# Boom block and second router of a two-layer kernel: another order of TensorE's and ScalarE's work for the two batches

### What is the reference?

```python
# third block, last part; then the norm between the blocks
h = _ln(x, ln_boom_g, ln_boom_b)
h = jax.nn.gelu(jnp.einsum('bsd,ed->bse', h, Wb) + bb, approximate=False)
h = jnp.einsum('bse,de->bsd', h, Wu) + bu
return x + h
...
# fourth block: 16 experts, 2 for each token
logits = x_tokens @ router_w + router_b
probs = jax.nn.softmax(logits, axis=-1)
vals, idx = jax.lax.top_k(probs, K)
...
pos = (jnp.cumsum(oh_e, axis=0) * oh_e).sum(axis=1) - 1
...
expert_inputs = jnp.zeros((E, C, d), x.dtype).at[idx_flat, pos_c].add(x_pair)
expert_outputs = jax.vmap(_mlp)(expert_inputs, w_gate, w_up, w_down)
```

### What was edited?

The order of issue changes on three engines; no operation is added or left out. On TensorE the first chunk's up-projections are spread between the four turns, both down-projections of the first batch come ahead of the up-projections of chunk 2, and the turns and logits of the first batch stand among the up-projections of chunk 2. On ScalarE the gelus of chunk 2 move behind the two copies of the turned result, and those of chunk 3 behind the exponential and the copies into `XI`. On VectorE each chunk's `finish` follows its own `begin`.

```diff
--- before.py
+++ after.py
@@ -974,27 +974,36 @@
 
         for c in range(NC):
             turn(4, c, c, lambda t: XS[:, t, :], 4 + c)
-            if c >= 2:
-                boom_up(0, 2 * c - 4)
-                boom_up(0, 2 * c - 3)
-
-        def route1(b):
+            if c >= 1:
+                boom_up(0, c - 1)
+        boom_up(0, 3)
+
+        def turn_result(b):
             for c in (2 * b, 2 * b + 1):
                 turn(5, c, c, lambda t: X[:, t, :], 4 + c)
+
+        def logits1(b):
             for c in (2 * b, 2 * b + 1):
                 logits(5, c, c, rw[:], E1)
 
         pe.wait_ge(in_moe, 16 * 12)
-        for c in range(1, NC):
-            for f in range(4):
-                boom_up(c, f)
-            if c < NC - 1:
-                boom_down(c - 1)
-        route1(0)
-        boom_down(NC - 2)
+        for f in range(4):
+            boom_up(1, f)
+        boom_down(0)
+        boom_down(1)
+        boom_up(2, 0)
+        boom_up(2, 1)
+        turn_result(0)
+        boom_up(2, 2)
+        boom_up(2, 3)
+        logits1(0)
+        for f in range(4):
+            boom_up(3, f)
+        boom_down(2)
         positions(1, 0, E1)
-        boom_down(NC - 1)
-        route1(1)
+        boom_down(3)
+        turn_result(1)
+        logits1(1)
 
         def up1(j, x, n, w):
 
@@ -1304,19 +1313,21 @@
             act.wait_ge(prob_sub, b + 1)
             act.activation(Lb[:, t, :], La[:, t, :], ACT.Exp).then_inc(prob_exp, 1)
 
-        for c in range(3):
+        for c in range(2):
             gelu(c)
         for b in range(NB):
             pair = (2 * b, 2 * b + 1)
             for c in pair:
                 deviation(c)
-            if b == 0:
-                gelu(3)
             for c in pair:
                 turned(5, c, c, xt, bank0=4)
+            if b == 0:
+                gelu(2)
             prob(b)
             for c in pair:
                 rows_of(X, c)
+            if b == 0:
+                gelu(3)
         act.sem_inc(xe_taken, 2)
         act.sem_inc(ye_taken, 2)
         for j in range(2 * NC):
@@ -1727,8 +1738,8 @@
 
 
         norm(X, X, tok_ready, lambda c: add_chunk(X, X, 4 * NC + c, c, 4 + c), False,
-             lambda begin, finish: [(begin, 0), (begin, 1), (finish, 0), (finish, 1), (choose1, 0),
-                                    (begin, 2), (begin, 3), (finish, 2), (finish, 3), (choose1, 1)])
+             lambda begin, finish: [(begin, 0), (finish, 0), (begin, 1), (finish, 1), (choose1, 0),
+                                    (begin, 2), (finish, 2), (begin, 3), (finish, 3), (choose1, 1)])
 
         chain(dve.tensor_tensor(top[:, 4, :], top[:, 0, :], top[:, 2, :], ALU.add))
         chain(dve.tensor_scalar(top[:, 4, :], top[:, 4, :], 1e-9, None, ALU.add))
```

### Where does the old version spend its time?

How to read it: one execution, slowest core, us unless ns; L and a number is a source line. 1 busy time by engine, 2 the same in 40 slices (tenths; PEclk the granted TensorE clock), 3 DMA queues, 4 the chain that set the end, 5 groups by cost and what they waited for, 6 DMA issues and landing times.

```text
span 1207.7 us, 22752 instructions
## 1 busy us (share of the span) xinstructions
PE 1020.4 (84%) x8232; PEld 436.4 (36%) x8233; DVE 913.9 (76%) x1420; ACT 783.3 (65%) x1563; POOL 210.8 (17%) x207
## 2 busy tenths in 40 slices
PE   6599989999999999999999975479997455868990
PEld 3222222222222222222222224346665433735660
DVE  5899989999999999999999957445554677463334
ACT  2269979999999999999999973134443543421333
POOL 7210000000000000000000002712222250073662
PEclk9679999999999999999999996589999686878995
DMA  3488950000000000000000009311110300011423
GB/s 120 144 222 213 160 88 15 8 8 15 15 10 6 14 15 12 4 15 15 15 1 2 2 8 319 108 33 34 37 32 22 104 3 0 1 38 50 122 80 105
DMA packets 76833, 66.85 MB, mean 55 GB/s; under 512 B 9386, under 2 KB 66111, under 8 KB 76743
## 3 DMA queue, kind: packets, MB, share of 16 engines
q1 hardware_dynamic: 70647, 53.91, 18.5%
q0 software_dynamic: 6096, 11.71, 3.2%
HBM read 34.93 MB, written 33.04 MB: 56 GB/s over the span
## 4 chain that ended last, share of the span: by engine, by line
PE 61%; DVE 11%; ACT 10%; issue 8%; POOL 4%; DMA 3%; SPq 2%; DVEq 0%; POOLq 0%; ACTq 0%
PE PVp L745 20%; PE ST L734 18%; ACT E L1129 8%; PE SM L872 6%; POOL xslots L585 3%; PE SM L1043 3%; PE SM L692 2%; DVE mx L1415 2%; PE ST L1053 2%; PE ST L719 2%; DVE XS L1496 1%; PE PVp L889 1%; DVE U L1654 1%; DVE stats L1481 1%; SPq L400 1%
## 5 line engine op out<-in xcount | busy, mean ns | idle before, releaser
L1415 DVE TENSOR_REDUCE mx<-SM 128x1 f32<-128x1024 f32 x512 | 592.0, 1218 | 43.2 <-PE SM L692 43.2
L1129 ACT ACTIVATE E<-ST 128x512 f32<-128x512 f32 x1024 | 553.0, 600 | 55.1 <-PE ST L734 43.3
L692 PE MATMUL SM<-KG,QG 64*128 64x512 bf16 x1024 | 332.0, 392 | 10.4 <-DVE mx L1415 4.2
L734 PE MATMUL ST<-Q,KG 64*128 64x512 bf16 x1024 | 325.0, 385 | 6.0 <-ACT E L1129 5.2
L745 PE MATMUL PVp<-E,Vw 128*32 128x256 f32 x4096 | 321.3, 391 | 0.4 <-ACT E L1129 0.4
L585 POOL DMA_INDIRECT xslots<-XI,idx x64 | 63.5, 993 | 760.7 <-DVE idx L1568 741.9
L745 PEld LDWEIGHTS PVp<-E,Vw 128*32 128x32 f32 x4096 | 84.4, 108 | 189.7 <-ACT E L1129 173.3
L734 PEld LDWEIGHTS ST<-Q,KG 64*128 64x128 bf16 x1024 | 67.9, 93 | 232.7 <-ACT E L1129 197.2
L692 PEld LDWEIGHTS SM<-KG,QG 64*128 64x128 bf16 x1024 | 65.3, 94 | 42.6 <-DVE mx L1415 37.8
L1650 DVE TENSOR_TENSOR A<-SM,B 128x512 f32<-128x512 f32 x39 | 27.0, 692 | 71.1 <-PE SM L872 71.0
L1235 ACT ACTIVATE A<-A 128x512 f32<-128x512 f32 x39 | 24.6, 632 | 77.8 <-DVE A L1650 77.8
(11 more groups left out here) (311 smaller groups left out, 1098.9 us busy)
## 6 DMA issues: line engine op xcount, KB each, us to landing
xslots<-XS SPq DMA_DIRECT2D x4, 2064.0 KB, 34.4
xslots<-XS SPq DMA_DIRECT2D x1, 3096.0 KB, 13.2
QG<-qrows SPq DMA_DIRECT2D x64, 48.0 KB
KG<-krows SPq DMA_DIRECT2D x64, 48.0 KB
XE<-xslots SPq DMA_DIRECT2D x39, 64.5 KB, 1.8
VF<-xslots SPq DMA_DIRECT2D x16, 129.0 KB, 2.4
orows<-XS POOLq DMA_DIRECT2D x4, 512.0 KB, 7.0
W1A<-in_W1a SPq DMA_DIRECT2D x8, 256.0 KB, 6.8
```

The costliest lines, as they stand in the source:

```text
L692: ins = pe.matmul(SM[n % 2][:, C * h:C * (h + 1)], QG[g % GB][r, P * qt:P * (qt + 1)], KG[g % GB][r, aa % 2, C * h:C * (h + 1)], start=Tru ...
L734: pe.matmul(bank[:], KG[g % GB][r, aa % 2, P * k:P * (k + 1)], Q2[p % 2][r, :], start=True, stop=True).then_inc(st_ready, 1)
L1129: act.activation(E[s % NE][:, aa, :], ST[n % 3][:], ACT.Exp).then_inc(st_taken, 1)
L1415: dve.reduce_max(mx[p % 2][:, m // 4, aa:aa + 1], SM[n % 2][:], AX).then_inc(sm_taken, 1)
```

### How long did it take before?

| what | value |
|---|---|
| time, median of 3 runs | 1210.54 us (1207.65 to 1211.96) |
| the profiled execution's own time | 1209.51 us |
| its span in the profile | 1207.7 us |
| PE (TensorE matmul) busy | 1020.4 us, 84% |
| DVE (VectorE) busy | 913.9 us, 76% |
| ACT (ScalarE) busy | 783.3 us, 65% |
| POOL (GpSimd) busy | 210.8 us, 17% |
| xslots<-XI,idx, 64 indirect DMAs of POOL | 63.5 us, 993 ns each |

### Did it help?

The kernel needs nearly the same time, 0.42% less.

The kernel with the change took 1204.04 us (median of 11 runs, 1201.79 to 1206.58), the kernel before it 1207.65 us (11 runs, 1203.76 to 1211.96). The ratio is 0.9958, 95% interval 0.9942 to 0.9973. By the ratio that is about 5 us faster, between 3.3 and 7.0; the two medians lie 3.6 us apart.

What follows compares the result with a forecast made beforehand. It took GpSimd's 32 uninterrupted indirect DMAs behind the router as the bound: first idx about 5 us earlier, second 4 us, second batch's DMAs 4.3 us, experts unchanged, giving 1206.0 us, range 1202.5 to 1209.0.

Steps and rivals of the forecast that it cites:

- The end hangs on both indices: GpSimd's 32 indirect DMAs run without a pause behind the router, so the end moves only if both batches' idx come earlier.
- The spread lets the last turn and the gelus start 1.2 us earlier: TensorE, first chunk: spreading its up-projections starts the last turn, and with it the gelus, about 1.2 us earlier, an estimate.
- The second down-projection ends 3.3 us sooner by its new place: TensorE: chunk 2's eight up-matmuls, which fill the 3.3 us between the down-projections, go behind the second one.
- From there to the logits about the same: Second down-projection to logits: 6.6 us before, about the same with the norm chunk by chunk and two up-projections between.
- case of 2.6 us: Clock falls in the idle time between the turns and slows the two up-projections too; 2.6 us of gain are left.
- The logits keep their duration: First batch's 16 logit matmuls on TensorE stay at the low clock's 3.60 us for both chunks.
- the better case: At the high clock the 16 logit matmuls take half of 3.60 us, so the gain would be 6 us.
- Choice, positions and idx were to keep their durations: First batch's router steps behind the logits last as before: idx near 1051.8, about 5 us earlier, first DMA near 1052.7.
- The extra table load of the last gelus hides behind the choice: The added table load for the last gelus is hidden behind the choice.
- The norm chunk by chunk costs the second batch 1 us: Second batch's norm waits for both square roots, about 1 us more, so its idx gains only 4 us.
- The experts follow unchanged: Behind the second batch's DMAs, which start 4.3 us earlier, the experts follow unchanged.

### Why was the prediction right in its size, and where its steps were wrong?

The forecast was 4.5 us less (1210.5 to 1206.0 us, range 1202.5 to 1209.0), with the indirect DMAs behind the router as what sets the end. Measured were 1204.04 us and a ratio of 0.9958 (0.9942 to 0.9973), about 5 us less. The kernel before took 1207.65 us beside it, not 1210.5, so the difference and not the absolute time is what can be compared. The time lay in the range and the main mechanism held. That the size came so near is in part luck, as several errors of the sum nearly cancelled; they are added up at the end of this section. Times with a stage's start are counted from VectorE's first addition of the boom stage, at 1003.25 us before and 1001.11 us after; a chunk is 512 tokens, and idx holds the slots of a batch's tokens.

**The main cause.** The first batch reaches GpSimd's indirect DMAs 7.0 us earlier, the second 6.0 us earlier, counted from the stage's start (first DMA at 47.5 instead of 54.5 us, the seventeenth, which is the second batch's first, at 69.2 instead of 75.2). Two parts bring it. One is that the second down-projection no longer stands behind chunk 2's up-projections: with these alone put back ahead of it the seventeenth came 3.6 us later. The other is the spread of chunk 0's up-projections between the turns: with that undone alone it came 2.6 us later, and with that done alone on the kernel before it came 4.5 us earlier than there. The terms of the 7.0 us, from the two traces: gelus 2.5 us earlier, second down-projection a further 3.4 us, from there to the start of the logits 0.5 us less (6.12 against 6.65 us), logits at the high clock 1.75 us; and 1.2 us lost again at the exponential. The second batch loses 1.0 us of the 7.0 in its norm.

**The end hangs on both indices: right.** The second batch's DMAs started 1.19 us behind its idx before and after, and in the traces of all the other runs too. So a still earlier first batch would by itself bring nothing.

**The spread lets the last turn and the gelus start 1.2 us earlier: too small, it was 2.2 and 2.5 us.** The prediction gave no working for the 1.2 us. Ahead of the last turn four of the eight matmul instructions had taken 3.62 us, and only two are left there, so the order alone is worth about 1.8 us, an estimate. The rest is TensorE's clock: with the first up-projection in the gap behind the second turn it rose 13.1 us into the stage instead of 16.4, and the last turn took 0.60 us for its four transposes instead of 0.92.

**The second down-projection ends 3.3 us sooner by its new place: right, it was 3.4 us.** The eight matmul instructions ahead of it took 3.60 us in the trace before, and the kernel with them put back showed 3.3 us at its end.

**From there to the logits about the same: nearly.** It was 6.12 us, not 6.65. With the old order of VectorE's norm put back alone it was 8.36 us: the norm released the first turn later, the clock fell at the end of the second turn, and the two up-projections ahead of the logits took 3.52 us instead of 1.88. The prediction had this fall as its case of 2.6 us; it did not come in the kernel with the whole change.

**The logits keep their duration: wrong.** The likeliest case left them at 3.60 us and priced the high clock only as the better case. They took 1.85 us. Before, the granted clock had fallen to half (0.63, then 0.50) in the stretch where TensorE had only two turns to do in 3.2 us; now two of chunk 2's up-projections stand ahead of the first turn and two behind the second, and it stayed at 1.00. With two idle-time matmuls added to the kernel before, and nothing else, the logits took 1.96 us and the first DMA came 1.7 us earlier, so the clock is shown as the cause of the 3.60 us. The same run shows the limit of it: the second batch's last down-projection then ran at the low clock (5.42 against 3.79 us), the seventeenth DMA gained 0.8 us, and the time did not move (ratio 1.0005, 0.9994 to 1.0016). The Trainium skill, "TensorE: Matmul & The Clock Gate", section "What's actually happening", has a clock gate with two states, half and full rate, set by how busy the array has been; the 0.50 and 1.00 of this trace agree.

**What was left out: the exponential behind the late gelus.** Choice, positions and idx were to keep their durations. But ScalarE runs chunk 2's gelus up to 1037.99 us, then loads the exponential's table until 1039.29, while VectorE had its input ready at 1038.09. From the end of the logits to the exponential it was 2.26 us, against 1.06 before: 1.2 us on the path, in a place where the table load used to hide in the wait. So only about 0.55 us of the 1.75 us from the faster logits shortened the path, an estimate: at 3.60 us they would have held up the exponential by only that much more. The Trainium skill, "ScalarE: Activation LUTs", section "What ACT_TABLE_LOAD costs", has about 1283 ns for a load and a drain of about 1380 ns with it, some 2.66 us for each switch. The trace agrees with the first (1.28 us) and not with the sum: the gelus before the load end 0.02 us ahead of it, the exponential starts 0.01 us behind it, so the switch cost 1.31 us here, and the measurement decides.

**The extra table load of the last gelus hides behind the choice: right.** From the exponential to the first indirect DMA it was 9.34 us in both kernels.

**The norm chunk by chunk costs the second batch 1 us: right.** From idx to idx 20.30 us became 21.33 us, and with the old norm order 20.30 us again.

**What was not foreseen: part of it is given back at the experts.** "The experts follow unchanged" failed. From the seventeenth DMA to the end of the span it took 129.30 us before and 130.40 us after, 1.1 us more. Before, the clock fell while TensorE waited for the experts' rows, some 2 us ahead of their first turn, and was back 4.9 us after its start (1103.51 to about 1108.36 us). After, it fell only 0.9 us behind the start of that turn and was back 7.7 us after it (1095.24 to about 1102.96 us), so all of the low stretch lay on the experts' work. Over all eight traces this tail falls in two groups: 129.3 to 129.8 us in the five where the first turn already ran at the low clock (0.98 to 0.99 us), 130.3 to 130.4 us in the three where it was faster (0.65 to 0.76 us). The kernel with only the spread undone is in the first group, at 129.6 us, which makes up part of what it loses at the DMAs. No run changed the clock here alone, so this cause is argued and not shown.

**The sum.** It said 4.3 us at the second batch's first DMA and 4.5 us in the time. Its own terms give less: 1.2 and 3.3 us put the end of the second down-projection at 1032.6, not 1032.2, and the second batch's DMAs start 1.19 us behind idx and not 0.9, so about 3.5 us. To that come 1.3 us for the spread, 0.1 us for the down-projection, 0.5 us up to the logits and 0.55 us for the logits net of the exponential: the 6.0 us of the traces. Then 1.1 us were lost at the experts, which leaves 4.9 us between the two traces. That the 6.0 us equal what the prediction had for the high clock is luck too, as the clock at the logits brought only a small part of them.

What stays open: how the time of the full change divides between its two parts. The traces give 2.6 and 3.6 us at the seventeenth DMA when either is undone, but the timed ratios of the kernels with one part undone (0.9964 and 0.9983), and of the one with the spread alone (0.9973), have intervals that touch that of the full change.

### What carries over to other kernels?

Where a serial engine at the end of a stage takes two batches in turn, find what starts each: moving the first batch up pays only as far as the second one's start moves too. Price the matmuls that you move at the clock that the new order will have, and look at the thin stretches: filling one in can double the rate of what follows, but it may only push the fall onto a later piece of work. When an activation is put into what used to be a wait, look which table load hid there. And before paying for a faster step, look whether the next one waits for it: the logits gained 1.75 us here, and at most about 0.55 us of it reached the exponential.

### What did the runs show of the hardware that had not been expected?

- Two parts of a change that each gain are not to be added where both win the same clock: 4.5 and 3.4 us alone, 6.0 us together.
- Two matmuls whose results nobody reads made 16 logit matmuls take 1.96 us instead of 3.60, and gained nothing in the whole time (ratio 1.0005): a later down-projection took 5.42 us instead of 3.79.
- The same kernel in two executions had the fall of the clock at slightly different places against its own work: 3.60 and 3.26 us for the same 16 matmuls behind the same wait of 1.43 us.
- Two up-projections in the same place of TensorE's order took 1.88 us with one order of VectorE's norm and 3.52 us with the other, as the clock fell at their start in the second case and stayed up in the first.
- A switch of ScalarE's table between two functions cost 1.31 us from the end of the one to the start of the other.
